# Combining the experts' outputs and applying the last layer norm on VectorE instead of GpSimd, in a fused decoder layer

**Profile.** The page is one execution under the profiler, slowest core; times in us unless marked ns, Lnnn a source line. Parts: engine busy times, 40 slices in busy tenths (PEclk is TensorE's granted clock), DMA queues, the critical chain, the costliest instruction groups (busy, mean ns, idle before and its releaser), DMA issues.

```text
span 2555.7 us, 32967 instructions
## 1 busy us (share of the span) xinstructions
PE 1787.0 (70%) x9438; PEld 1353.5 (53%) x9438; DVE 2120.9 (83%) x6346; ACT 778.2 (30%) x2209; POOL 1044.4 (41%) x1196
## 2 busy tenths in 40 slices
PE   3247887888688878887888330457796667857884
PEld 2134666667566756665667310235574445745673
DVE  1999999899999999999999999988998898952000
ACT  1242146313631363145313100251222611234221
POOL 6502441364246414550564467344562663230103
PEclk7557998999799979997999665568897678976997
DMA  8000241325133423342334120000253003530243
GB/s 266 13 1 7 95 166 46 131 99 170 64 113 112 153 75 103 129 134 75 105 124 164 55 76 8 19 1 9 93 202 116 17 3 104 202 122 1 95 145 123
DMA packets 175118, 238.59 MB, mean 93 GB/s; under 512 B 28657, under 2 KB 148074, under 8 KB 174954
## 3 DMA queue, kind: packets, MB, share of 16 engines
q1 hardware_dynamic: 140874, 194.46, 22.7%
q10 hardware_dynamic: 27936, 25.44, 3.1%
q0 software_dynamic: 6144, 16.79, 2.0%
HBM read 202.09 MB, written 33.16 MB: 92 GB/s over the span
## 4 chain that ended last, share of the span: by engine, by line
DVE 41%; PE 28%; ACT 10%; POOL 10%; issue 7%; DMA 3%; ACTq 1%; SPq 0%; POOLq 0%; DVEq 0%; PEldq 0%
DVE ps L1483 8%; DVE ps L1464 7%; PE ps L627 7%; DVE prod L1456 6%; ACT probs L818 5%; PE ps L618 5%; DVE terms L1471 5%; DVE terms L1466 3%; PE ps L571 3%; PE ps L564 3%; POOL in_rows L1015 2%; PE ps L521 2%; DVE rec_out L1412 1%; ACT eT L826 1%; DVE rec_in L1412 1%
## 5 line engine op out<-in xcount | busy, mean ns | idle before, releaser
L1483 DVE TENSOR_REDUCE ps<-terms 128x64 f32<-128x320 f32 x1024 | 449.0, 484 | 0.0
L1464 DVE TENSOR_REDUCE ps<-prod 128x16 f32<-128x272 f32 x1024 | 397.7, 434 | 0.0
L1471 DVE TENSOR_TENSOR terms<-ps,rec_out 128x256 f32<-128x256 f32 x1024 | 381.7, 415 | 0.0
L618 PE MATMUL ps<-xg,fc 128*128 128x128 f32 x2848 | 360.0, 288 | 30.8 <-PE ps L627 12.4
L1456 DVE TENSOR_TENSOR prod<-ps,rec_in 128x256 f32<-128x256 f32 x1024 | 381.4, 414 | 0.0
L618 PEld LDWEIGHTS ps<-xg,fc 128*128 128x128 f32 x2848 | 349.1, 203 | 53.7 <-issue 45.2
L627 PE MATMUL ps<-pj,hT 128*128 128x256 f32 x1424 | 344.2, 397 | 34.6 <-ACT hT L897 34.6
L627 PEld LDWEIGHTS ps<-pj,hT 128*128 128x128 f32 x1424 | 273.0, 197 | 90.6 <-ACT hT L897 54.7
L1130 POOL TENSOR_TENSOR oprod<-SE_out,rec_q 128x320 f32<-128x320 f32 x171 | 147.3, 861 | 419.9 <-DVE SE_out L1475 419.8
L564 PE MATMUL ps<-xtf,fc 128*128 128x512 f32 x512 | 248.9, 627 | 14.7 <-ACT vec L783 14.7
L571 PE MATMUL ps<-pj,hT 128*128 128x256 f32 x1024 | 239.6, 386 | 0.0
(11 more groups left out here) (208 smaller groups left out, 2936.4 us busy)
## 6 DMA issues: line engine op xcount, KB each, us to landing
fc<-in_wfcT SPq DMA_DIRECT2D x80, 1024.0 KB, 5.2
pj<-in_wpT SPq DMA_DIRECT2D x80, 1024.0 KB, 8.2
xg_rows<-in_rows ACTq DMA_DIRECT2D x105, 128.0 KB, 2.1
out_rows<-y ACTq DMA_DIRECT2D x89, 128.0 KB, 5.6
in_rows<-o_rows SPq DMA_DIRECT2D x2, 2176.0 KB, 17.4
out_rows<-o_rows SPq DMA_DIRECT2D x2, 2176.0 KB, 17.0
xtp<-in_xT SPq DMA_DIRECT2D x32, 128.0 KB, 2.5
xin<-in_x SPq DMA_DIRECT2D x8, 512.0 KB, 6.7
```

The source lines that it names most:

```text
L618: i = mm(ps[:, UP + g // 4, g % 4 * P:(g % 4 + 1) * P], fc[:, par, c, g * P:(g + 1) * P], xg[:, c], start=c == 0, stop=c == KC - 1)
L1464: red(SE[:, old, cols, HD:EH].rearrange("p v n -> p n v"), prod[:, :, cols, 0:HD + 1], AX.X, ALU.add).then_inc(step_done, 1)
L1471: tt(terms[:, cols, :, 0:NV], SE[:, old, cols, HD:EH].unsqueeze(2).to_broadcast([P, HC, HD, NV]), rec_out[:, c].unsqueeze(1).to_broadcast( ...
L1483: red(SE[:, new, cols, 0:HD], terms[:, cols, :, 0:NV + 1], AX.X, ALU.add).then_inc(step_done, 1)
```

**Timings so far.**

| | before |
|---|---|
| time, median of 3 (lowest to highest) | 2559.82 us (2557.46 to 2580.05) |
| the profiled execution: time / span | 2557.46 us / 2555.7 us |
| DVE busy | 2120.9 us (83%), 6346 instructions |
| PE busy | 1787.0 us (70%) |
| POOL busy | 1044.4 us (41%), 1196 instructions |
| ACT busy | 778.2 us (30%) |
| share of the chain that ended last | DVE 41%, PE 28%, ACT 10%, POOL 10%, issue 7%, DMA 3% |
| mean granted TensorE clock | 0.817 |

**Task.**

```python
x = layernorm(x + recurrent_attention(x, ...))     # a scan over 1024 positions, 16 heads of 16x16 state
x = layernorm(x + cross_attention(x, ctx, mask, ...))
# mixture of experts
h_sh = gelu(einsum('bsd,nfd->bsnf', x, Wfc_sh));  shared_out = einsum('bsnf,ndf->bsd', h_sh, Wproj_sh)
h_r = gelu(einsum('bsd,efd->bsef', x, Wfc_r));    expert_out = einsum('bsef,edf->bsed', h_r, Wproj_r)
routed_out = einsum('bsed,bse->bsd', expert_out, combine)   # combine: two weights per token that are not zero
x = layernorm(x + shared_out + routed_out)
```

**Patch.** Both multiplications by the tokens' weights and both additions go from POOL (four operations of 128x1024) to DVE (eight `scalar_tensor_tensor` of 128x256, each a multiplication and an addition). The subtraction of the mean and the multiplication by the reciprocal deviation go from POOL (two operations of 128x1024) to DVE (four `tensor_scalar` of 128x256, the form of the other layer norms). The two tiny operations for the reciprocal deviation stay on POOL. The statistics of this norm now use the same small tiles as the others. The gathers and the combination get other slots.

```diff
-        ln_of = [(sb("mv", [P, B, 2]), sb("rstd", [P, B]))] * 3 + [(sb("mv_out", [P, B, 2]), sb("rstd_out", [P, B]))]
+        mv = sb("mv", [P, B, 2])
+        rstd = sb("rstd", [P, B])
...
-            def combine(m):
-
-                pool.wait_ge(acc_sb, m * 2 + 3)
-                pool.wait_ge(w_done, m * 2 + 2)
-                pool.wait_ge(gathered, (m + 1) * (MOVES * 16))
-                wide = lambda a: a.unsqueeze(2).to_broadcast([P, B, D])
-                tt(y_back[:, 0], y_back[:, 0], wide(w_tok[:, m % 2, 0]), ALU.mult).then_inc(combined, 1)
-                tt(y_back[:, 1], y_back[:, 1], wide(w_tok[:, m % 2, 1]), ALU.mult).then_inc(combined, 1)
-                pool.wait_ge(combined, m * WEIGHTED + 1)
-                tt(y_out[:, :], y_out[:, :], y_back[:, 0], ALU.add).then_inc(combined, 1)
-                pool.wait_ge(combined, m * WEIGHTED + 3)
-                tt(y_out[:, :], y_out[:, :], y_back[:, 1], ALU.add).then_inc(combined, 1)
-
-            def last_norm(m):
-
-                mv, rstd = ln_of[LN_3]
-                rsqrt(LN_3, m)
-                pool.wait_ge(ln_rstd[LN_3], m * 2 + 2)
-                tt(y_out[:, :], y_out[:, :], mv[:, :, 0].unsqueeze(2).to_broadcast([P, B, D]), ALU.subtract).then_inc(ln_out[LN_3], 1)
-                pool.wait_ge(ln_out[LN_3], m * 2 + 1)
-                tt(y_out[:, :], y_out[:, :], rstd[:, :].unsqueeze(2).to_broadcast([P, B, D]), ALU.mult).then_inc(ln_out[LN_3], 1)
...
-                    jobs.append((at["combine"], lambda: combine(f)))
-                    jobs.append((at[LN_3] + 1, lambda: last_norm(f)))
+                    jobs.append((at[LN_3] + 1, lambda: rsqrt(LN_3, f)))
...
-            def last_stats(t, m, at):
+            def combine(t, m, at):
 
                 if t == at:
-                    dve.wait_ge(combined, m * WEIGHTED + WEIGHTED)
-                    layer_norm(0, 0, LN_3, m, y_out[:, :, :], y_out[:, :, :])
+                    dve.wait_ge(acc_sb, m * 2 + 3)
+                    dve.wait_ge(w_done, m * 2 + 2)
+                    dve.wait_ge(gathered, (m + 1) * (MOVES * 16))
+                    for k in range(2):
+                        for b in range(B):
+                            if k:
+                                dve.wait_ge(combined, m * MOVES + b + 1)
+                            nc.vector.scalar_tensor_tensor(y_out[:, b], y_back[:, k, b], w_tok[:, m % 2, k, b:b + 1], y_out[:, b],
+                                                           ALU.mult, ALU.add).then_inc(combined, 1)
+
+            def last_norm(t, m, at):
+                layer_norm(t, at, LN_3, m, y_out[:, :, :], y_out[:, :, :], (combined, m * MOVES + MOVES))
...
                     if f is not None:
-                        last_stats(t, f, at[LN_3])
+                        combine(t, f, at["combine"])
+                        last_norm(t, f, at[LN_3])
...
-                last_stats(t, 6, BOUND_AT["divisors"])
-            last_stats(0, 7, 0)
+                combine(t, 6, BOUND_AT["combine"])
+                last_norm(t, 6, BOUND_AT[LN_3])
+            for t in range(2):
+                combine(t, 7, 0)
+                last_norm(t, 7, 0)
...
-FREE_AT = {1: 1, "minima": 38, "divisors": 56, "divided": 63, "resid": 68, 2: 68, "routing": 84, "gather": 82, "scatter": 93, "combine": 101, 3: 106}
-BOUND_AT = {"gated": 3, 0: 3, "x_plus": 9, 1: 9, "minima": 17, "divisors": 35, "divided": 38, "resid": 41, 2: 41, "routing": 51, "gather": 26, "scatter": 60, "combine": 46, 3: 50}
+FREE_AT = {1: 1, "minima": 38, "divisors": 56, "divided": 63, "resid": 68, 2: 68, "routing": 84, "gather": 82, "scatter": 93, "combine": 98, 3: 99}
+BOUND_AT = {"gated": 3, 0: 3, "x_plus": 9, 1: 9, "minima": 17, "divisors": 35, "divided": 38, "resid": 41, 2: 41, "routing": 51, "gather": 14, "scatter": 60, "combine": 34, 3: 35}
```

More of the change, by code:

```diff
@@ L66 @@
 MOVES = 2 * B
-WEIGHTED = 4
 PREP, PREP_KEPT = 42, 58
@@ L303, in store_tile @@
             def store_tile(m):
-                sp.wait_ge(ln_out[LN_3], m * 2 + 2)
+                sp.wait_ge(ln_out[LN_3], m * B + B)
                 sp.dma_start(one(out, m).rearrange("m g b d -> g (m b) d"), y_out[:, :, :]).then_inc(out_stored, 16)
@@ L1001, in rsqrt @@
             def rsqrt(kind, n):
-                mv, rstd = ln_of[kind]
                 pool.wait_ge(ln_mv[kind], n * B + B)
@@ L1023, in gather @@
                     if m:
-                        pool.wait_ge(combined, m * WEIGHTED)
+                        pool.wait_ge(combined, m * MOVES)
                 nc.gpsimd.indirect_dma_start(y_back[:, k, b], None, out_rows[m % 2],
@@ L1209, in _ @@
                 gather(6, i)
-            combine(6)
-            last_norm(6)
+            rsqrt(LN_3, 6)
             rsqrt(LN_2, 7)
@@ L1216, in _ @@
                 gather(7, i)
-            combine(7)
-            last_norm(7)
+            rsqrt(LN_3, 7)
         @block.vector
```

**Estimate beforehand.** The scan on VectorE was taken as the limit for tiles 0 to 5, with room on GpSimd. The terms +28 - 13 - 5 + 3 - 8 gave +5 us, that is 2565 us, 8 times in 10 between 2547 and 2580.

**Effect.** Slower: a run takes 0.66% more time than it did.

The changed kernel takes 2578.06 us (median of 20 runs, 2572.56 to 2583.51) where the kernel before takes 2559.59 us (median of 20 runs; one of them took 2580.05 us, the others 2557.46 to 2563.09): the ratio is 1.0066, with a 95% interval of 1.0055 to 1.0077. It is slower, by 17 us by the ratio and 18.5 by the medians, though less than 1%.

What follows compares the result with a forecast made beforehand.

Steps and rivals of the forecast that it cites:

- terms of cost: In the scan's six tiles: 28 us for the moved operations on VectorE and 3 us of waiting for the reciprocal deviation.
- relief: In the scan: 13 us of VectorE's waits for GpSimd's additions and 5 us of waits for operands and output terms saved.
- tail: Tile 7's combination and norm at the chain's end: 5.4 us and 2.4 us saved by running on VectorE, together 8 us.
- VectorE's wait for GpSimd's additions: In the scan: four of VectorE's five such waits, 13.4 us, go away; the longest, 175.8 us, is the idle end.
- a DVE operation of that shape takes 0.41 us, pipelined about 0.38: Price of each moved 128x256 operation on VectorE: about 4.6 us a tile, 28 us for six tiles on the scan's path.
- The wait for the reciprocal: In the scan, VectorE may wait for the reciprocal deviation, which it now needs soon: 0.5 us a tile, 3 us in all.
- GpSimd's relief: GpSimd loses about 12 us of work a tile; 5 us of VectorE's waits for operands and output terms are saved.
- The way to slower that was named in the forecast: In each period VectorE stands for gathers and reciprocal; only the tail is saved, 28 us plus some 1.5 a tile stay: 2589 us.

**Why the prediction was right on the class and short on the size.**

Forecast was 2565 us, within 2547 to 2580, with 88% for a change within 1%. The time is 2578.06 us, 17 us slower than before by the ratio of 1.0066; time and class are inside what was forecast, but the forecast rise was 5 us, less than a third of it, and the time lies only 2 us below the upper end of the range. That it lies inside owes something to luck: the terms of cost were some 21 us too small, and relief and tail gave back 5 us more than forecast.

- **Main cause: the normalisation on VectorE.** The change moved two things to the engine that bounds the scan, the combination of the experts' rows and the normalisation of their sum. With the normalisation alone given back to GpSimd the kernel took 2555.88 us and the scan 27.9 us less; with the normalisation alone moved to VectorE it took 2575.51 us, and the scan 20.8 us more than before. The normalisation costs its operations (16.2 us over six tiles) and the wait for GpSimd's reciprocal (7.3 us), and nothing in the scan is given back for it, as before it ran on GpSimd where VectorE did not wait for it. How large the price is hangs on where the work stands: with both moves kept and the work hung into the scan at the places of the kernel before, the kernel took 2565.04 us and the scan was 13.1 us shorter than in the changed kernel.
- **The combination being almost free: as forecast in direction.** It was said that VectorE's wait for GpSimd's additions, 13.4 us, would go; it went. With the combination alone on VectorE the scan was only 4.3 us longer: its operations cost 23.8 us, and the scan got back these 13.4 us and 6.9 us of waits for output terms.
- **The step that failed: "a DVE operation of that shape takes 0.41 us, pipelined about 0.38".** It gave 28 us for all twelve operations in six tiles; they took 41.4 us, 25.2 for the combination and 16.2 for the normalisation. With GpSimd idle, behind the scan, the eight and the four take 3.25 and 1.38 us, which is 27.8 us for six tiles: the price was right for an undisturbed VectorE, and the missing 13.6 us came with GpSimd's work beside it (shown for the 7.9 us of the normalisation by the run that follows; for the 5.7 us of the combination it is argued from the trace, where it is stretched only beside GpSimd's tensor operations). The 0.41 was the median of the same operation in other norms, and the row that it was read from had a maximum of 1361 ns beside it, which I passed over. With GpSimd made to stand still meanwhile, no operation of the normalisation took over 0.42 us, four took 1.38 us where they had taken 2.94, and the kernel took 2566.4 us. The Trainium skill, page SBUF — State Buffer, section SBUF: two separate sides, says that the two engines contend for one pair of ports, held by one of them for a whole instruction, whenever VectorE runs in a two-port mode or has two inputs in SBUF (the latter only against a GpSimd operation that reads SBUF). This trace agrees: the `tensor_scalar` form went from 1.38 to 2.94 us, the form with two SBUF inputs from 1.67 to 3.28 us, and the scan's products, with one input in PSUM, had a median of 415 ns in both kernels and never took over 479. In which mode the `tensor_scalar` ran no row shows.
- **The wait for the reciprocal, forecast at 3 us, was 7.3 us in the scan.** In the changed kernel the normalisation follows close behind the combination, and GpSimd has scatters to issue before it comes to the reciprocal; one of them, beside the combination, took 2.87 us where the next took 0.98. With the work hung into the places of the kernel before, two or three steps of the scan lie between the combination and the statistics, and GpSimd is done with its scatters by then: the wait in the scan was 2.0 us, although a scatter beside the combination took 3.04 us there too. The same page and section warns that a DMA issued by GpSimd stalls under a two-port VectorE operation since its descriptors can't be written. Here the VectorE operations were those with two SBUF inputs, and they held a scatter up as well: in tiles 0 to 2 of the changed kernel one took 2.87 to 2.88 us, while in the kernel before, with no combination on VectorE, none took over 1.26 us.
- **GpSimd's relief, forecast at 5 us, was 6.9 us**, all of it in the waits for output terms; the 21.6 us of waits for a new block's operands didn't move. By the code GpSimd issues its last preparations behind the output terms of a block's last step, whatever its load; that this is why was argued, not shown.
- **Not foreseen: some 4 us more**, mostly other waits, for ScalarE at the division of the attention and at the router and for TensorE, with TensorE at a lower granted clock ahead of one of them. Some 4 us of such waits went when GpSimd was kept quiet; what starts them was not shown.
- **The way to slower that was named in the forecast came in part.** It was that the waits change their name, VectorE standing for the gathers and for the reciprocal in each period, for 2589 us. For the gathers VectorE never stood in the scan; for the reciprocal it did, 7.3 us.
- **The tail, forecast at -8 us, was -10.5 us.** From the start of the last combination to the end of the span it was 18.8 us before (2536.89 to 2555.7) and 11.1 us after (2566.04 to 2577.1), 7.7 us as forecast; the other 2.8 us lie ahead of it and are not explained.

The chain at the end of the changed kernel (start us, us, what):

```profile
2563.19 2.73 DMA y_back<-out_rows,rows
2566.04 3.27 DVE y_out L1383 x8
2569.33 1.42 DVE stats L1210 x4
...
2571.59 1.08 POOLq L80
2572.70 0.41 DVE y_out L1218
```

The work that was 8.5 us of GpSimd is 3.3 us of VectorE there, and no neighbour disturbs it: the same move is a gain behind the scan and, as for the normalisation, a loss within it.

**What to carry to other kernels.**

Before work is moved onto the bounding engine, split it by what waits for it: the half that the bounding engine stood waiting for may move at no cost (4.3 us here), the half that nobody waited for costs its full time and more (20.8 us alone, where its undisturbed operations are 8.3 us). Price an operation between VectorE and GpSimd by its duration beside the other's work, of which a maximum far above the median in a row is the first sign, and look at both sides: each holds the other up. Where such an operation must stay, let the neighbour stand still for its 1.4 us, or leave some steps of other work ahead of it, so that what it needs from the neighbour is ready; each of these alone brought 10 to 13 us back.

**What was not expected of the hardware.**

- Four fp32 128x256 operations of VectorE take 1.38 us alone and 2.94 us beside a run of GpSimd tensor operations (3.83 us at worst); a single one went to 1432 ns from 409. GpSimd's own operations beside them stayed at 1.06 us (1.12 beside the form with two SBUF inputs). An indirect DMA that it issued during VectorE's combination took 2.87 us instead of 0.98.
- A wait made longer on purpose can shorten a kernel: GpSimd standing some 1.5 us idle a tile made it 10 us faster than the changed kernel by the ratios (1.0026 against 1.0066), 12.5 us by the spans.
